# Folding of weights in a latent attention: first products of two heads on both row halves, smaller portions, five unread products

## The edit

The first products of head n and head n + 8 are issued one after the other on rows 0 to 63 and 64 to 127. They are spread in four portions of eight over the last four calls of `out_weights`, and both groups are reported ready at once. `keep_busy` is a new product of the identity with 512 columns of the tables, whose result nobody reads; it is called five times, the first time after ScalarE's third copy. The two inputs of the first products are laid out on 128 rows and loaded by four transfers instead of two.

```diff
-            def first_products(g, heads):
+            def first_products(heads):
                 for n in heads:
-                    h = g * half + n
                     for j in range(2):
-                        last = nc.tensor.matmul(ps_r1[g][j][0:QC, n * DC:(n + 1) * DC], raw["qr"][:, h, j * QC:(j + 1) * QC],
-                                                raw["kr"][:, h, :], start=True, stop=True)
+                        for g in range(2):
+                            rows = slice(DR * g, DR * g + DR)
+                            last = nc.tensor.matmul(ps_r1[g][j][0:QC, n * DC:(n + 1) * DC], raw["qr"][rows, n, j * QC:(j + 1) * QC],
+                                                    raw["kr"][rows, n, :], start=True, stop=True)
                 return last
+
+            def keep_busy():
+                nc.tensor.matmul(ps_b[0][:, :], ident, consts[:, 0:512], start=True, stop=True)
 ...
-            for g in range(2):
-                out_weights(2 + g, 0)
-                first_products(g, range(0, half // 2))
-                out_weights(2 + g, 1)
-                first_products(g, range(half // 2, half)).then_inc(s["r1_made"], 1)
+            for pair in range(2, 4):
+                for n in range(2):
+                    out_weights(pair, n)
+                    at = 2 * (2 * (pair - 2) + n)
+                    last = first_products(range(at, at + 2))
+            last.then_inc(s["r1_made"], 2)
+            pe.wait_ge(s["b_ready"], 3)
+            keep_busy()
             for g in range(2):
                 second_products(g)
+                keep_busy()
             for g in range(2):
                 third_products(g)
+                keep_busy()
 ...
-            "qr": sb2("qr", [DR, HEADS, DCQ]),
-            "kr": sb2("kr", [DR, HEADS, DC]),
+            "qr": sb2("qr", [2 * DR, HEADS // 2, DCQ]),
+            "kr": sb2("kr", [2 * DR, HEADS // 2, DC]),
 ...
-            sp.dma_start(raw["qr"][:, :, :], d["d_wqr"]).then_inc(got_d, 16)
-            sp.dma_start(raw["kr"][:, :, :], d["d_wkr"]).then_inc(got_d, 16)
+            for g in range(2):
+                rows, heads = slice(DR * g, DR * g + DR), slice(HEADS // 2 * g, HEADS // 2 * g + HEADS // 2)
+                sp.dma_start(raw["qr"][rows, :, :], d["d_wqr"][:, heads, :]).then_inc(got_d, 16)
+                sp.dma_start(raw["kr"][rows, :, :], d["d_wkr"][:, heads, :]).then_inc(got_d, 16)
```

More of the change, by code:

```diff
@@ L2100, in program @@
         with phase:
-            fold_weights(nc, "fold", lambda n: scope(n, phase), moments, consts, ident, [(got_d, 7 * 16)], raw,
+            fold_weights(nc, "fold", lambda n: scope(n, phase), moments, consts, ident, [(got_d, 9 * 16)], raw,
                          d_a, d_b, lastT, last_roped, keys_early, d["consts"], d["ctx"])
```

## The program it belongs to

```python
def _L1_xattn_ref(hidden_q, kv_c, Wq, w_kc_q, w_kc_kv, W_qr, W_kr, Wo):
    q_hk = (hidden_q @ Wq.T).reshape(b, s, H, K)          # H 16, K 128
    q_big = jnp.einsum('bshk,hkq->bshq', q_hk, w_kc_q)    # q 192
    ...
    q_r = jnp.einsum('bshq,hqr->bhsr', q_big, W_qr)       # r 64
    k_r = jnp.einsum('bld,hdr->bhlr', kv_rope, W_kr)      # d 64
    scores = jnp.einsum('bhsr,bhlr->bhsl', q_r, k_r)
    attn = jax.nn.softmax(scores, axis=-1)
    ctx_c = jnp.einsum('bhsl,bld->bhsd', attn, kv_rope)
    ctx_lat = jnp.einsum('bhsd,hkd->bshk', ctx_c, w_kc_kv)
    return ctx_lat.reshape(b, s, H * K) @ Wo.T
```

## The kernel as it stood

| | |
|---|---|
| median of 3 runs | 1324.23 us (1317.57 to 1327.89) |
| the profiled execution, its own time | 1319.93 us |
| its span in the trace | 1318.1 us |
| TensorE busy | 1224.0 us, 93% of the span |
| VectorE busy | 773.1 us, 59% |
| ScalarE busy | 523.5 us, 40% |
| mean granted TensorE clock | 0.957 |

### Its profile

How to read it: one execution, slowest core, us unless ns; L and a number is a source line. 1 busy time by engine, 2 the same in 40 slices (tenths; PEclk the granted TensorE clock), 3 DMA queues, 4 the chain that set the end, 5 groups by cost and what they waited for, 6 DMA issues and landing times. The chain is left out here.

```text
span 1318.1 us, 33017 instructions
## 1 busy us (share of the span) xinstructions
PE 1224.0 (93%) x12817; PEld 947.0 (72%) x12818; DVE 773.1 (59%) x1978; ACT 523.5 (40%) x1506; POOL 227.5 (17%) x297
## 2 busy tenths in 40 slices
PE   3999899999999689999979999999879998899997
PEld 1777688887888469887957777777558886646664
DVE  3788755544554455553257888888848998402221
ACT  0666454334443212211045555556515664112221
POOL 0500000000000000000145455555200000032222
PEclk9999999999999889999589999999988998699999
DMA  8200000000000057000001111111165000122221
GB/s 259 97 0 0 1 1 1 0 0 0 0 0 0 1 136 199 0 0 13 21 11 50 51 48 37 36 48 49 35 222 179 0 0 20 53 78 36 41 45 13
DMA packets 54224, 58.79 MB, mean 45 GB/s; under 512 B 12176, under 2 KB 46096, under 8 KB 53520
## 3 DMA queue, kind: packets, MB, share of 16 engines
q1 hardware_dynamic: 50080, 53.67, 14.4%
q0 software_dynamic: 4080, 4.22, 1.6%
HBM read 48.38 MB, written 10.41 MB: 45 GB/s over the span
## 5 line engine op out<-in xcount | busy, mean ns | idle before, releaser
L1481 ACT ACTIVATE xattn_exps<-xattn_ps_s,xattn_top 128x256 f32<-128x256 f32 x256 | 117.8, 474 | 77.3 <-DVE xattn_top L1546 77.3
L597 PEld LDWEIGHTS attn_ps_q<-attn_xnT,w_b_q 128*128 128x128 f32 x1024 | 118.8, 193 | 12.6 <-issue 12.6
L649 PE MATMUL attn_ps_out<-w_b_o,attn_oT 128*128 128x256 f32 x512 | 116.5, 387 | 9.0 <-ACT attn_oT L718 5.5
L597 PE MATMUL attn_ps_q<-attn_xnT,w_b_q 128*128 128x128 f32 x1024 | 123.4, 277 | 0.0
L649 PEld LDWEIGHTS attn_ps_out<-w_b_o,attn_oT 128*128 128x128 f32 x512 | 98.3, 195 | 24.0 <-issue 6.4
L1070 POOL TENSOR_TENSOR fold_last_cos<-raw_last,all_consts 64x64 f32<-64x64 f32 x1 | 0.3, 313 | 566.5 <-POOLq L882 566.5
L696 ACT COPY attn_qT<-attn_ps_q 128x512 f32<-128x512 f32 x64 | 38.0, 594 | 148.3 <-PE attn_ps_q L597 148.3
L1553 DVE STREAM_TRANSPOSE xattn_expsT<-xattn_exps 128x1024 f32<-128x1024 f32 x64 | 79.4, 1241 | 21.0 <-ACT xattn_exps L1481 21.0
L1543 DVE TENSOR_REDUCE xattn_raw_top<-xattn_ps_s 128x4 f32<-128x1024 f32 x64 | 77.8, 1215 | 15.9 <-PE xattn_ps_s L1392 15.7
L1417 PE MATMUL xattn_ps_o<-all_d_b,xattn_ctxT 128*128 128x256 f32 x256 | 63.4, 404 | 17.3 <-POOL xattn_ctxT L1321 17.1
L1392 PE MATMUL xattn_ps_s<-xattn_kT,xattn_qT 64*32 64x256 f32 x2048 | 69.9, 382 | 3.1 <-ACT xattn_exps L1481 3.1
(11 more groups left out here) (304 smaller groups left out, 2552.3 us busy)
## 6 DMA issues: line engine op xcount, KB each, us to landing
xattn_inverse<-xattn_inverse_rows SPq DMA_DIRECT2D x32, 256.0 KB, 4.1
all_c<-in_ctx SPq DMA_DIRECT2D x64, 64.0 KB, 1.9
moe_gate<-in_f_gate SPq DMA_DIRECT2D x8, 512.0 KB, 8.0
moe_up<-in_f_up SPq DMA_DIRECT2D x8, 512.0 KB, 7.9
moe_down<-in_f_down SPq DMA_DIRECT2D x8, 512.0 KB, 9.5
sorted_x<-all_zeros SPq DMA_DIRECT2D x1, 2944.0 KB, 14.1
experts_x_in<-sorted_x SPq DMA_DIRECT2D x23, 128.0 KB, 2.3
all_x<-in_x SPq DMA_DIRECT2D x4, 512.0 KB, 9.3
```

The lines of the kernel that those rows point to most:

```text
L597: last = nc.tensor.matmul(ps_q[g % 2][:, h * P:(h + 1) * P], wq[:, c, head * DH:(head + 1) * DH], xnT[u][:, c, :], start=(c == 0), stop=(c ...
L649: last = nc.tensor.matmul(ps_out[:, 0:DIM], oT[:, h, :, :].rearrange("p b q -> p (b q)"), wo[:, h, :], start=(h == 0), stop=(h == HEADS - 1))
L1481: nc.scalar.activation(exps[g % 2][:, nkeys * k:nkeys * (k + 1)], ps_s[g % 2][:, nkeys * k:nkeys * (k + 1)], ACT.Exp, bias=top[u][:, n:n + ...
```

## Timing with the edit

About level: a run takes 0.49% less time than it did.

| | before | after |
|---|---|---|
| median of 20 runs | 1319.37 us (1314.68 to 1327.92) | 1319.08 us (1300.79 to 1325.51) |
| ratio | | 0.9951 [0.9927, 0.9975] |
| the profiled execution, its own time | 1319.93 us | 1321.13 us |
| its span | 1318.1 us | 1319.2 us |
| mean granted TensorE clock | 0.957 | 0.960 |

The medians are 0.3 us apart. The ratio shows more, 0.5%, because it leaves out executions over 1.5% above a kernel's fastest, which is eight of the 20 of the changed kernel, whose fastest is 1300.79 us, and none of the kernel before; the medians are what counts here.

A forecast was written before the change was run, and what follows sets the result against it. TensorE was taken to set the pace in the fold, its last 31 us at half clock. 13.9 + 3.5 - 4.65 - 0.6 = 12.2 us off, and an estimated 1 us more in the next stage; forecast 1311 us, range 1304 to 1324.

The forecast's parts named there:

- sum of 12.2 us off: Whole fold: 13.9 us off second and third products plus 3.5 off first products, less 4.65 for unread products and 0.6 waiting.
- A fall midway gives about 1318: Side case in the fold: the clock falls partway through, giving a kernel time of about 1318 us; no chance of its own.
- one unread product covers most of it, about 0.6 us remains: Ahead of the second products: the 1.28 us copy stands open, an unread product hides most, about 0.6 us is added.
- if the clock holds: Condition on the second and third products: with TensorE's clock staying full, some 13.9 us come off.
- a long run of 64-column products: Claimed cause in the fold: such a run lowers the granted clock from 1.00 to 0.50 and doesn't bring it back.
- Second and third products at full clock: Fold's last two product stages: about 13.9 us needed at full clock instead of 27.8, so some 13.9 us off.
- Side-by-side first products: Start of the fold: two heads on the two row halves overlap, first products end at 629.1 instead of 632.6, 3.5 us off.
- Unread products: In the fold: five added products of 512 columns, about 0.93 us each at full clock, 4.65 us added in all.
- Every one on the path: Claim that all five unread products in the fold lengthen the kernel's time, 4.65 us in all.
- The next stage: Stage after the fold: starts at full clock, an estimated 1 us more off.

## Afterwards

### Why the prediction was right or wrong

The prediction was 1311 us, with 1304 to 1324 as its range; the medians are 1319.08 us after and 1319.37 before. The range held the time, but the case that its sum of 12.2 us off stands on, that TensorE's clock holds through the second and third products, came in few executions at most: 5 of 20 took under 1314 us, and none of these was traced. "A fall midway gives about 1318" is what was measured. The prediction gave neither a cause nor a working for that case, so that the range held the time is in part luck.

**The main cause.** The change reports both groups of first products ready at once, so VectorE's copies of group 0 no longer run under the first products, and TensorE stands still for 0.33 us just ahead of 32 narrow instructions. Behind that pause the granted clock falls to 0.50, some 3 us into the second products, and most of the rest of the fold is slow again: it took 36.9 and 41.2 us in two profiled executions, against 39.6 before. With one of the two copies of group 0 moved to ScalarE, which takes the pause away and leaves TensorE's work as it was, the clock held, the fold took 26.4 us and the kernel 1309.20 us against 1318.82. The other way round, the kernel before with the unread products alone took 1309.39 us, and 1321.36 us once its groups too were reported together and a pause of 0.32 us arose (on two chips, where the kernel before took 1319.52 and 1318.82 us). In each pair the second products start at most 0.5 us later within the fold with the pause than without (8.9 against 8.4 us after its first product, 11.5 against 11.0). A later start alone doesn't order the outcomes: at 11.0 us the clock held, at 8.9 it fell. Of each of these variants one execution was traced; that the others went the same way is read from their times, all six up to 1312.72 us with the pause taken away and all twelve from 1317.92 us with it put in.

**The step that failed.** The prediction saw the pause: "one unread product covers most of it, about 0.6 us remains". As a wait that was nearly right, 0.33 us. It was booked as time alone, and the same sum took for granted "if the clock holds". What the pause cost was the clock behind it.

**What the clock does.** In the kernel before, the clock was at 1.00 up to 629 us and at 0.50 to the end of the fold, with TensorE busy throughout; it went down there without any pause. The stretches of its trace (range, length, busy time of PE, PEld, DVE, ACT and POOL with counts, PEclk, DMA share, GB/s):

```profile
620.80:629.00 8.20, 8.15 (x78) 6.30 (x80) 1.28 (x2) 1.76 (x3) 1.32 (x5) 1.00 0.33 79
629.00:630.00 1.00, 1.00 (x5) 0.26 (x4) 0.00 (x0) 0.10 (x1) 0.00 (x0) 0.51 0.57 154
630.00:660.00 30.00, 30.00 (x144) 29.80 (x144) 7.35 (x35) 0.48 (x1) 5.53 (x8) 0.50 0.04 10
```

The prediction put this down to a long run of 64-column products. In that trace the fall came earlier, among the first products, where four instructions of 256 columns follow every 16 of 64. A long run did come before the fall in the changed kernel without its unread products: the clock fell some 3 us into its second products and stayed down to the end of the fold.

The Trainium skill, "TensorE: Matmul & The Clock Gate", Part 1 (The HAM clock gate), has it that the throttled state is the default and activity releases it, and that the chip judges activity over windows that run freely and don't begin anew with the kernel. The two levels agree with the 1.00 and 0.50 of every trace here (2.4 and 1.2 GHz). No run shows the windows themselves; a judgement at moments of the chip's own choosing would fit that the same changed kernel took from 1300.79 to 1325.51 us.

**The terms of the sum.** Second and third products at full clock: 13.9 us forecast; where the clock held, four groups took 3.52 us each (632.42 to 635.94 in the kernel with the unread products alone), 14.1 us. Side-by-side first products: 3.5 us forecast; the stages ahead of the first unread or second product took 7.4 us after the change and 11.7 before, 4.3 us less. Some 1.6 us of that is the clock's early fall in the kernel before: with the same first products, one head after the other, at full clock the same stages took 10.1 us. So working two heads side by side is itself worth 2.7 us. Unread products: 0.93 us each forecast, 0.92 measured at full clock and 1.81 at half (635.57 to 637.38 in the changed kernel). "Every one on the path" was wrong for the fifth at full clock: it runs beside VectorE's last copy, and ScalarE's table load, with which the next stage begins, comes 1.4 us behind the end of the fold's last copy with it (659.72 to 661.12 us after the change) as without it (661.43 to 662.85 us before). Each size is within 1 us of its forecast; that the clock would hold, on which the largest of them depends, was not so.

**The next stage.** An estimated 1 us was to come from its start at full clock. It didn't: there the clock is at 0.50 again from 662 to 665 us after the change, and from ScalarE's table load to the first products of scores the stage took 8.44 us before and 8.56 us with the unread products alone, where the fold had ended at 1.00.

**What brings gain, and what doesn't.** The unread products alone brought 10.1 us (1319.52 less 1309.39). The side-by-side first products without unread ones brought nothing that can be told from zero (ratio 0.9997 [0.9975, 1.0018]), since the clock fell all the same. Where the clock held, they made the fold shorter (26.4 us without the pause, against 29.1 us with the unread products alone, one profiled execution each), but the medians, 1309.20 and 1309.39 us on two chips, don't show it. Four more unread products held the clock in spite of the pause, 1311.57 us, at 0.92 us each.

**Open.** The change without the pause has a fold 13.2 us shorter than the profiled one of before, and these two executions are 12.6 us apart (1307.36 and 1319.93 us), but its ratio of 0.9939 [0.9917, 0.9960] stands for 5 to 11 us. The executions of either kernel spread over 6 to 10 us, so one pair of them doesn't give the gain; what makes the spread is not shown. Nor was it tried how short a pause must be, and it stays open why the clock of the kernel before fell during the first products in its profiled execution, when the same sequence at the start of two other kernels (the two with unread products added to it) kept it. The pause alone doesn't lower the clock where a wide product follows after 16 narrow instructions.

### What to carry to other kernels

Where a stretch of narrow products is close to losing TensorE's full clock, a wait of a third of a microsecond ahead of it is priced by what it does to the clock of the 14 us behind it, not by its length: look at every hand-over that a reordering makes later, and cover it wholly. Unread wide products paid here only where the clock stayed up (0.92 us each, against 1.81 at half), so price a filler at both clocks. When the executions of a kernel spread into two heaps, compare the mean granted clock of each heap before reading one trace as the kernel.

### What the runs showed of the hardware that was not expected

The granted clock fell although TensorE had been busy from the start of the fold but for 0.33 us, and in the kernel before without even that pause. In the changed kernel it stayed at 0.50 for some 20 us although unread products of 2.02 us came between, and rose only behind the third of them, or not before the end of the fold in another execution. Two heads on the two row halves overlapped almost fully: 16 instructions of first products took 0.82 us against 1.50 us from start to next start. After the fold TensorE stood idle for 2.2 us at the stage boundary (659.47 to 661.63 us), and the clock was at 0.50 from 662 to 665 us although it had been 1.00 from 655 to 659.
